# The last samples of a recommendation kernel multiplied singly, one head for the last quarter, and a small first index load

### What does this kernel compute?

```python
h = relu(dense_x @ bw1 + bb1)                       # 512 x 13 -> 256
x_bottom = relu(h @ bw2 + bb2)                      # 512 x 128
sparse_embs = emb_tables[field_idx, sparse_x]       # 26 rows of 128 for each sample, fp32
combined = concatenate([x_bottom[:, None, :], sparse_embs], axis=1)      # 512 x 27 x 128
interactions = einsum('bfd,bgd->bfg', combined, combined)
x_int = interactions[:, rows, cols]                 # the 351 pairs f < g
t = relu(concatenate([x_bottom, x_int]) @ tw1 + tb1)                     # 128
t = relu(t @ tw2 + tb2)                                                  # 64
return sigmoid(t @ tw3 + tb3)
```

### What does the change do?

The last group has six units, of 4, 3, 2, 2, 1 and 1 chunks. Its samples 0 to 31 are multiplied as before. `late_samples` gives the last four units samples 34 to 43, 44 to 53, 54 to 58 and 59 to 63; each goes to its own bank, one sample in a matmul (32 x 26), the last unit two at once. Samples 32 and 33 of that group are in none of these sets, so that their places in `pairs` keep what an earlier group left. The blocks are copied by ScalarE, but for half of the last set and 4 of the 16 places of samples 0 to 31, which are VectorE's. The two last heads are one of 128 samples. The first chunk's indices come by a load of their own (128 x 2 numbers, issued first), with their own three VectorE instructions. `keep_busy` stays ahead of transposes in groups 2, 4 and 6 alone, and three calls stand behind the last products.

```diff
-LAST_UNITS = UNITS[:3] + [(10, 12), (12, 13)]
+LAST_UNITS = UNITS[:2] + [(7, 9), (9, 11), (11, 12), (12, 13)]
+BUSY_GROUPS = (2, 4, 6)
-HEADS = [(0, TURN), (TURN, 2 * TURN), (2 * TURN, 3 * TURN), (3 * TURN, 3 * TURN + GROUP),
-         (3 * TURN + GROUP, BATCH)]
+HEADS = [(t * TURN, (t + 1) * TURN) for t in range(ROUNDS)]
+def samples_after(c1):
+    return c1 * P // SPARSE
+PLACES = [(s, j) for s in range(QUAD) for j in range(SPLIT)]
...
+        def late_samples(u):
+            b0 = max(samples_after(LAST_UNITS[u][0]), BATCH_QUADS * QUAD)
+            b1 = samples_after(LAST_UNITS[u][1])
+            bank = {2: products[1][:, 0:BANK], 3: products[1][:, BANK:2 * BANK],
+                    4: products[0][:, 0:BANK], 5: products[0][:, BANK:2 * BANK]}[u]
+            return b0, b1, bank
+        def take_late(copy, u, odd=None):
...
+            for j in range(SPLIT):
+                g0, g1 = j * PART, min((j + 1) * PART, SPARSE)
+                last = copy(dst[SLOT * j:SLOT * (j + 1), 0:g1 - g0, :], src[:, g0:g1, :])
...
+            sp.dma_start(first_raw[:, :], first_index_base).then_inc(first_loaded, 16)
             sp.dma_start(raw[:, :], index_base).then_inc(index_loaded, 16)
...
+            pool.wait_ge(first_ready, 1)
+            nc.gpsimd.indirect_dma_start(
+                rows[:, 0, :], None, table, bass.IndirectOffsetOnAxis(first_index[:, :], 0)
+            ).then_inc(gathered[0], 16)
...
+            dve.wait_ge(first_loaded, 16)
+            nc.vector.tensor_scalar(first_in[:, :], first_raw[:, 0:1], float(VOCAB - 1), float(-VOCAB),
+                                    ALU.min, ALU.max).then_inc(first_parts, 1)
+            nc.vector.tensor_scalar(first_wrap[:, :], first_raw[:, 0:1], 0.0, float(VOCAB),
+                                    ALU.is_lt, ALU.mult).then_inc(first_parts, 1)
+            dve.wait_ge(first_parts, 2)
+            nc.vector.scalar_tensor_tensor(first_index[:, :], first_in[:, :], first_raw[:, 1:2],
+                                           first_wrap[:, :], ALU.add, ALU.add).then_inc(first_ready, 1)
...
             fields_in(LAST, 1)
             fields_in(LAST, 2)
-            last_pairs_in(1, 0, (0, 1), 0, 2)
+            dve.wait_ge(multiplied, BATCHES * LAST + 1)
+            take_pairs(nc.vector.tensor_copy, LAST, 0, PLACES[:4]).then_inc(taken_dve[0], 1)
             fields_in(LAST, 3)
-            last_pairs_in(2, 1, (0,), 0, 1)
             fields_in(LAST, 4)
-            last_pairs_in(3, 1, (0, 1), 1, 2)
+            fields_in(LAST, 5)
+            dve.wait_ge(multiplied, BATCHES * LAST + 5)
+            take_late(nc.vector.tensor_copy, 5, 0).then_inc(taken_dve[1], 1)
...
+            take_pairs(nc.scalar.copy, LAST, 0, PLACES[4:]).then_inc(taken_act[0], 1)
+            act.wait_ge(multiplied, BATCHES * LAST + 2)
+            take_late(nc.scalar.copy, 2).then_inc(taken_act[1], 1)
...
+            relu1(ROUNDS - 1)
+            relu2(ROUNDS - 1)
+            sigmoid(ROUNDS - 1)
...
-                    if k > c0:
+                    if k > c0 and group in BUSY_GROUPS:
                         keep_busy(block_T, 1)
...
+            def multiply_late(u, step, first=0, last=GROUP):
...
+                for i in range(first, min(last, b1 - b0), step):
+                    n = min(step, b1 - b0 - i)
+                    some = fields[:, LAST * GROUP + b0 + i:LAST * GROUP + b0 + i + n, :]
+                    ins = nc.tensor.matmul(bank[0:n * SLOT, i * SPARSE:(i + n) * SPARSE], some,
+                                           some[:, :, 1:1 + SPARSE], start=True, stop=True)
...
             transposes(LAST, 1)
-            layer1(3)
             multiply(LAST, 1)
-            layer2(3)
             transposes(LAST, 2)
-            multiply(LAST, 2)
-            layer3(3)
-            transposes(LAST, 3)
+            pe.wait_ge(taken_dve[1], LAST)
+            pe.wait_ge(taken_act[1], LAST)
+            multiply_late(2, 1, 0, 6)
+            transposes(LAST, 3, 0, 1)
+            multiply_late(2, 1, 6)
+            transposes(LAST, 3, 1, 1)
+            multiply_late(3, 1, 0, 5)
             transposes(LAST, 4)
-            multiply(LAST, 3)
-            multiply(LAST, 4)
-            keep_busy(rows_T[0][:, 0:P], 4)
-            layer1(4)
-            layer2(4)
-            layer3(4)
+            multiply_late(3, 1, 5)
+            pe.wait_ge(taken_dve[0], GROUPS)
+            pe.wait_ge(taken_act[0], GROUPS)
+            multiply_late(4, 1)
+            transposes(LAST, 5)
+            multiply_late(5, 2)
+            keep_busy(top2_ps[:, 0:P], 3)
+            layer1(ROUNDS - 1)
+            layer2(ROUNDS - 1)
+            layer3(ROUNDS - 1)
```

More of the change, by code:

```diff
@@ L93, with dlrm @@
 WEIGHTS = TB3 + 1
-def dlrm(nc, index_base, dense_bw1, weights, pair_weights, table, out):
+def dlrm(nc, first_index_base, index_base, dense_bw1, weights, pair_weights, table, out):
     fp32, i32, u32 = mybir.dt.float32, mybir.dt.int32, mybir.dt.uint32
@@ L116, in dlrm @@
         top1_ps, top2_ps = ps("top1_ps", 1), ps("top2_ps", 1)
+        first_raw = sb("first_raw", [P, 2], i32)
+        first_wrap, first_in = sb("first_wrap", [P, 1], i32), sb("first_in", [P, 1], i32)
+        first_index = sb("first_index", [P, 1], u32)
         raw = sb("raw", [P, GROUPS * GROUP_CHUNKS + GROUP_CHUNKS], i32)
@@ L136, in dlrm @@
         gathered = [sem(f"gathered{c}") for c in range(GROUPS * GROUP_CHUNKS)]
+        first_loaded, first_parts, first_ready = sem("first_loaded"), sem("first_parts"), sem("first_ready")
         wrap_done, wrapped_done = sem("wrap_done"), sem("wrapped_done")
@@ L156, in unit_number, with take_pairs @@
             return NU * group + u
-        def take_pairs(copy, group, h, quadrants, b0=0, b1=BATCH_QUADS // BANK_QUADS):
+        def take_pairs(copy, group, h, places):
             src = products[h][:, :].rearrange("p (b c) -> p b c", c=BANK)[
@@ L165, in take_pairs @@
                 "p g (h b q s) -> p h s g b q", h=BATCHES, q=BANK_QUADS, s=QUAD)
[L166 to L170, removed]
+            for s, j in places:
+                g0, g1 = j * PART, min((j + 1) * PART, SPARSE)
+                last = copy(dst[SLOT * j:SLOT * (j + 1), h, s, 0:g1 - g0],
+                            src[SLOT * s:SLOT * (s + 1), s, g0:g1])
+            return last
+        def late_samples(u):
[5 more added lines that the diff above has]
+        def take_late(copy, u, odd=None):
+            b0, b1, bank = late_samples(u)
+            if odd is None:
+                src = bank[0:SLOT, 0:(b1 - b0) * SPARSE].rearrange("p (b g) -> p g b", g=SPARSE)
+                dst = pairs[:, :, GROUP + b0:GROUP + b1]
+            else:
+                n = (b1 - b0 + 1 - odd) // 2
+                src = bank[SLOT * odd:SLOT * (odd + 1), 0:n * 2 * SPARSE].rearrange(
+                    "p (d s g) -> p s g d", s=2, g=SPARSE)[:, odd]
+                dst = pairs[:, :, GROUP + b0 + odd:GROUP + b1:2]
+            for j in range(SPLIT):
+                g0, g1 = j * PART, min((j + 1) * PART, SPARSE)
+                last = copy(dst[SLOT * j:SLOT * (j + 1), 0:g1 - g0, :], src[:, g0:g1, :])
             return last
@@ L185, in _ @@
         def _(pool):
-            for c in range(GROUPS * GROUP_CHUNKS):
+            pool.wait_ge(first_ready, 1)
+            nc.gpsimd.indirect_dma_start(
+                rows[:, 0, :], None, table, bass.IndirectOffsetOnAxis(first_index[:, :], 0)
+            ).then_inc(gathered[0], 16)
+            for c in range(1, GROUPS * GROUP_CHUNKS):
                 group, k = divmod(c, GROUP_CHUNKS)
-                if c < 2:
-                    pool.wait_ge(index_ready, c + 1)
+                if c < 3:
+                    pool.wait_ge(index_ready, c)
                 if c >= 2 * LEAD:
@@ L234, in pairs_in @@
                 dve.wait_ge(multiplied, BATCHES * group + h + 1)
-                take_pairs(nc.vector.tensor_copy, group, h, (0, 1)).then_inc(taken_dve[h], 1)
+                take_pairs(nc.vector.tensor_copy, group, h, PLACES[:8]).then_inc(taken_dve[h], 1)
             fields_in(0, 0)
@@ L244, in _ @@
                 pairs_in(group, 1)
-            def last_pairs_in(n, h, quadrants, b0, b1):
-                dve.wait_ge(multiplied, BATCHES * LAST + n)
-                take_pairs(nc.vector.tensor_copy, LAST, h, quadrants, b0, b1).then_inc(taken_dve[h], 1)
             fields_in(LAST, 1)
             fields_in(LAST, 2)
-            last_pairs_in(1, 0, (0, 1), 0, 2)
+            dve.wait_ge(multiplied, BATCHES * LAST + 1)
+            take_pairs(nc.vector.tensor_copy, LAST, 0, PLACES[:4]).then_inc(taken_dve[0], 1)
             fields_in(LAST, 3)
-            last_pairs_in(2, 1, (0,), 0, 1)
             fields_in(LAST, 4)
-            last_pairs_in(3, 1, (0, 1), 1, 2)
+            fields_in(LAST, 5)
+            dve.wait_ge(multiplied, BATCHES * LAST + 5)
+            take_late(nc.vector.tensor_copy, 5, 0).then_inc(taken_dve[1], 1)
         @block.scalar
@@ L274, in pairs_in @@
```

(32 more changed lines are left out.)

### What did one profiled run look like?

One profiled execution on the slowest core, in us unless ns is written; L12 is line 12 of the kernel. 1 busy time (PEld: TensorE's weight loads), 2 busy tenths in 40 slices (PEclk: granted clock), 3 DMA queues, 4 the chain that ended last, 5 costly groups with the idle time before them and its releaser, 6 DMA issues.

```text
span 144.8 us, 1819 instructions
## 1 busy us (share of the span) xinstructions
PE 108.7 (75%) x618; PEld 88.2 (61%) x618; DVE 57.1 (39%) x223; ACT 42.2 (29%) x160; POOL 98.6 (68%) x108
## 2 busy tenths in 40 slices
PE   2996965895955976776658997666888977797772
PEld 1344854784944854754446985445768855796571
DVE  1802171261617162264416126534307144454740
ACT  4311050040505061042205035313205043237742
POOL 0777777777777777777777777777777777777000
PEclk9999599555699999789995599998557999689995
DMA  4522122222222122222212111222222211222000
GB/s 115 158 50 50 45 54 54 54 54 59 57 53 54 43 53 59 54 54 54 54 54 53 49 49 53 54 54 54 54 54 54 57 46 49 54 54 54 23 0 1
DMA packets 3797, 7.80 MB, mean 54 GB/s; under 512 B 1854, under 2 KB 1854, under 8 KB 3788
## 3 DMA queue, kind: packets, MB, share of 16 engines
q0 software_dynamic: 3328, 6.82, 18.6%
q1 hardware_dynamic: 434, 0.82, 2.0%
q10 hardware_dynamic: 26, 0.04, 0.1%
HBM read 7.67 MB, written 0.00 MB: 53 GB/s over the span
## 4 chain that ended last, share of the span: by engine, by line
POOL 31%; PE 31%; DMA 20%; issue 12%; DVE 3%; ACT 1%; DVEq 0%
POOL rows L192 31%; DMA rows<-table,row_index 18%; PE products L372 15%; PE rows_T L357 6%; PE top_ps L391 5%; PE rows_T L342 2%; DMA raw<-index_base 2%; DVE pairs L169 1%; PE top_ps L402 1%; DVE fields L227 1%; PE top_ps L384 1%; ACT top L281 1%; PE top_ps L409 1%; ACT top L288 0%; ACT probs L295 0%
## 5 line engine op out<-in xcount | busy, mean ns | idle before, releaser
L192 POOL DMA_INDIRECT rows<-table,row_index x104 | 98.4, 946 | 34.8 <-issue 26.8
L357 PE MATMUL rows_T<-w,rows 128*128 128x128 f32 x104 | 36.1, 349 | 28.3 <-DMA rows<-table,row_index 27.5
L169 ACT COPY pairs<-products 32x56 f32<-32x56 f32 (+3 forms) x140 | 33.1, 237 | 70.5 <-PE products L372 69.0
L227 DVE COPY fields<-rows_T 128x494 f32<-128x494 f32 (+6 forms) x83 | 22.3, 318 | 68.0 <-PE rows_T L357 67.6
L372 PE MATMUL products<-fields 128*128 128x104 f32 x256 | 42.4, 320 | 1.2 <-DVE fields L227 1.2
L357 PEld LDWEIGHTS rows_T<-w,rows 128*128 128x128 f32 x104 | 17.2, 165 | 40.7 <-DMA rows<-table,row_index 36.4
L372 PEld LDWEIGHTS products<-fields 128*128 128x128 f32 x256 | 40.0, 237 | 3.0 <-DVE fields L227 1.8
L169 DVE COPY pairs<-products 32x56 f32<-32x56 f32 (+3 forms) x132 | 31.3, 237 | 10.5 <-PE products L372 8.6
L342 PE MATMUL rows_T<-w 128*128 128x128 f32 x150 | 34.1, 320 | 0.0
L342 PEld LDWEIGHTS rows_T<-w 128*128 128x128 f32 x150 | 30.0, 249 | 0.6 <-issue 0.6
L391 PE MATMUL top_ps<-pairs,wp 128*128 128x128 f32 (+1 forms) x70 | 9.8, 287 | 0.8 <-DVE pairs L169 0.8
(11 more groups left out here) (16 smaller groups left out, 11.3 us busy)
## 6 DMA issues: line engine op xcount, KB each, us to landing
rows<-table,row_index POOLq DMA_INDIRECT x104, 2.5
wp<-pair_weights SPq DMA_DIRECT2D x1, 448.0 KB, 4.4
w<-weights SPq DMA_DIRECT2D x1, 291.5 KB, 2.9
raw<-index_base SPq DMA_DIRECT2D x1, 58.5 KB, 2.2
db<-dense_bw ACTq DMA_DIRECT2D x1, 39.0 KB
out<-probs SPq DMA_DIRECT2D x1, 2.0 KB
```

The source lines that it names most:

```text
L169: last = copy(dst[SLOT * j:SLOT * (j + 1), h, s, 0:g1 - g0, b0:b1], src[SLOT * s:SLOT * (s + 1), s, g0:g1, b0:b1])
L192: nc.gpsimd.indirect_dma_start(rows[:, c, :], None, table, bass.IndirectOffsetOnAxis(row_index[:, group, k:k + 1], 0)).then_inc(gathered[c ...
L227: ins = nc.vector.tensor_copy(fields[:, b:b + n, 1 + f:1 + f + nf], rows_T[v % 2][:, col:col + n * nf].rearrange("p (n f) -> p n f", f=nf))
L357: nc.tensor.transpose(block_T, rows[:, c, :], w[:, IDENT:IDENT + P]).then_inc(transposed, 1)
```

### How long did it take before?

| | |
|---|---|
| time, median of 3 runs | 146.22 us (146.18 to 146.33) |
| time of the profiled execution | 146.59 us |
| its span | 144.8 us |
| PE busy | 108.7 us (75%), 618 instructions |
| VectorE busy | 57.1 us (39%) |
| ScalarE busy | 42.2 us (29%) |
| GpSimd busy | 98.6 us (68%), 104 gathers of 946 ns with some 0.30 us between them |
| mean granted TensorE clock | 0.847 of full speed |
| granted clock, 130 to 141.3 us | 1.00 |

### What happened to the run time?

Run time went up by 2.0%.

The changed kernel takes 149.87 us, the median of 10 runs (147.85 to 150.34), against 146.27 us for the kernel before (10 runs, 145.73 to 147.56). The ratio is 1.0205, 95% interval 1.0158 to 1.0253: slower by some 2%.

The account below looks back on a forecast made before the run. GpSimd was taken to bound the kernel up to the last gather, then a serial tail. Layer 1 ending 2.2 us earlier gave near 144.0 us; an even chance of losing up to 1.9 to the clock made it 144.4, range 143.5 to 145.9.

Parts of the forecast that it names:

- The clock: Last group: with less TensorE work the granted clock may fall, about an even chance, giving back up to 1.9 us.
- The price at half clock: Tail: layer 1's 14 instructions take some 3.2 us against 1.75; with slower transposes, products, layers 2 and 3, up to 1.9.
- The gain at full clock: Tail: copies end near 137.2 instead of 139.2, layer 1 ends 2.2 us earlier, for a time near 144.0 us.
- the last transpose: Last unit's chunk: transposed near 135.1 us; no other VectorE copies in front, so fields are complete near 135.8.
- The start: Kernel start: a small index load and shorter instruction series bring the first gather, and all 104, some 0.3 us forward.
- Layer 1 of 128 columns costs as much as one of 64: Tail: layer 1's 14 instructions take about 1.75 us with 128 or 64 columns at the full clock.
- Copies, and ScalarE keeping up: Tail: four copies on each engine at about 0.2 us; ScalarE, with nearly all earlier blocks, should just keep up.
- strongest way to end slower: Last group: low clock throughout, with ScalarE 0.8 us behind in its 12 + 16 copies, gives 146.7 us; slower overall 0.06.
- Fewer unread matmuls in groups 0 to 5 buy nothing: Groups 0 to 5: removing unread matmuls gains nothing, as TensorE does not hold GpSimd back.

### Why was the prediction wrong?

**Main cause.** The changed kernel loses its time because TensorE runs at 1.2 GHz through the tail. Granted clock from 132 to 140 us: 1.00 before, 0.50 after. With unread matmuls put back in all eight groups the clock there stayed at 0.50 and the kernel took 149.28 us, 1.66% over the kernel before (0.95 to 2.37%); with 16 more of them in the last group, where TensorE waited anyway, the clock was 1.00 until layer 1 was over and the kernel took 145.89 us against 145.87 us, ratio 0.9984 (0.9954 to 1.0015). Nothing else differs between these two kernels; they ran on two chips, each beside the kernel before. Why the clock falls, in terms of how much work TensorE needs, stays open.

**The clock: named, and given too small a weight.** The prediction took an even chance that the clock would fall in part or in full, priced the fall at up to 1.9 us, and let it stand in the forecast of 144.4 us with 0.4 us over the 144.0 us of the full clock. The step that failed is this chance together with its price. The clock fell in the profile of the changed kernel and in those of three kernels made from it: with the unread matmuls back in all groups, with them back in all but the last, and with the last transposes moved ahead. The profile of before showed what the chance hung on: from 128 us on the clock was 1.00, TensorE worked without a gap from 128 to 132 us, and the diff took out of just these four microseconds the layer 1 of a head (14 instructions, 1.69 us) and unread matmuls. The Trainium skill, "TensorE: Matmul & The Clock Gate", section "What's actually happening", says that the throttled clock is the default and that activity releases it. The traces of the two kernels that kept the clock, the one before and the one with the 16 matmuls, agree: both were busy without a gap from 128 to 132 us and stayed at 1.00 to the end of layer 1, and the changed kernel, which had gaps there, fell. One execution does not: the kernel before with unread matmuls in groups 2, 4 and 6 alone, profiled at 150.12 us, had TensorE busy without a gap from 126 to 134 us and stayed at 0.50 until 142 us. So activity in this stretch explains the pairs here, and is not the whole rule.

The price at half clock is read from the two kernels that differ by the 16 matmuls alone, profiled at 149.03 and 145.82 us. The last transpose comes at 137.01 instead of 136.05 (0.96 us); from there to the end of the last products 1.83 instead of 1.39 (0.44 us); from there to the start of layer 1's pair matmuls 1.82 instead of 1.12 (0.70 us); these 14 take 2.85 instead of 1.74 (1.11 us). That is 3.21 us, and the two spans differ by 3.2 (147.2 and 144.0). The prediction had 1.45 us of its 1.9 for layer 1 (3.2 against 1.75) and 0.45 us for all else; measured are 1.11 for layer 1, in which the clock rose again behind 142 us, and 2.10 for what stands before it. Its 3.2 us for 14 instructions does not come out of its row, as six in 1.47 us make 3.4, but it is near what was measured: in the execution of 150.12 us an earlier head's 14 took 3.18 us at 0.50 throughout.

The third of these terms was in no forecast: the three unread matmuls behind the last products, meant to hold the clock, take 1.65 us at half clock and outlast the copies they stand beside. In the changed kernel the copies end at 139.40 and the pair matmuls of layer 1 begin at 140.46, 1.06 us after their inputs were there; at the full clock it is 0.37 us (138.19 and 138.56).

The changed kernel's own profile (148.12 us) has the terms 0.75, 0.45, 0.70 and 0.38 us, together 2.28; layer 1 is cheaper in it as the clock rose again behind 141 us. It is a quick execution, and most runs of the changed kernel took 149.2 to 150.0 us. Were the clock to rise as late in them as in the execution of 149.03 us, layer 1 would account for 0.7 us of their extra 1.8, by estimate (2.85 against 2.12); the rest is open, as none of them has a profile.

**The gain at full clock: wrong term, the last transpose.** The prediction had layer 1 end 2.2 us earlier if the clock held, near 139.0, for 144.0 us. With the clock at 1.00 it ended at 140.30, 0.9 us earlier than in the profile of before, and the time was 145.89 us, the same as before and already the top of the range. The prediction freed VectorE ahead of the last chunk, which is right, and put the transpose at 135.1. It did not follow TensorE's own queue. There the last transpose stands behind the single-sample products of the five samples that the chunk before it completes. These wait for the copy of that chunk's fields (134.75 transposed, 135.08 to 135.50 copied, 135.65 multiplied), so the last transpose came at 136.05, 0.95 us late. Most of what is left is the 0.37 us by which the unread matmuls and the matmul on `fields` that opens layer 1 outlast the copies; the sum had layer 1 start when the copies end. The tail was also read from a profile of 146.59 us: the median of the kernel before beside the run with the 16 matmuls was 145.87 us, 0.7 us under it, which takes up most of the 0.9 us; where the quicker executions win it is not shown. Moving the last transposes ahead in the queue gave 148.75 us at half clock (ratio 1.0121, 1.0049 to 1.0193, against 1.0205 for the whole change); at the full clock it was not run.

All kernels made from the changed one leave the products of samples 32 and 33 of the last group out. By estimate these are four instructions of some 47 ns at full clock (12 took 0.56 us), 0.2 us of TensorE's work, so the equal time at full clock is that of a kernel that does slightly less.

**The start: right in kind, smaller at the first gather.** The prediction gave the small index load and its three instructions 0.3 us for all gathers alike. Measured: 0.18 us at the first gather, 0.36 us at the last; where the difference arises was not followed. The load itself won 0.06 us, 2.12 against 2.18 for 58 times the bytes, and the three instructions the other 0.12. The Trainium skill, "DMA: Bandwidth & Descriptors", section "Anatomy of one DMA — SWDGE (gpsimd) path", puts a fixed cost of about 2.0 us on a DMA of the gather's kind; these two loads, of another kind, come out alike, with 2.12 us for 1 KB and 2.18 us for 58.5 KB.

**Layer 1 of 128 columns costs as much as one of 64: right.** 1.74 us at the full clock against 1.75.

**Copies, and ScalarE keeping up: right.** The last copies took 0.72 us against 1.67 us, and ScalarE was free 0.35 us before the last products at the full clock and 0.81 us before them in the changed kernel. The forecast's strongest way to end slower, the low clock together with a late ScalarE at 146.7 us, had the clock right and ScalarE wrong.

**Fewer unread matmuls in groups 0 to 5 buy nothing: right as far as it went.** GpSimd's gathers kept their pace of 1.25 us at half clock too. But leaving them out has a cost that the prediction did not charge: in the kernel before, leaving the same matmuls out in groups 0, 1, 3, 5 and 7 gave a ratio of 1.0076 (1.0019 to 1.0133) from the five quicker of ten runs, and a median of 149.06 us over all ten.

**Which part of the change takes the clock** is only partly split. Leaving out the unread matmuls alone cost 0.76% (0.19 to 1.33%) in the quicker half of its runs and 1.8% over all. Making one head of the last two alone cost 0.50% (0.07 to 0.93%), and the one profile of it, of a long execution, has the clock fall at 134 us. The small products alone were not run.

### What carries over to other kernels?

When a change takes TensorE work out of the stretch ahead of a serial tail, read the granted clock of that stretch and what holds it there before pricing the tail; real work that looks like an extra head may be what keeps the clock at 2.4 GHz. Price the tail twice, at both clocks, and follow the queue of every engine in it: a transpose queued behind products that wait for another engine's copy is as late as that copy. Filler matmuls belong where the engine waits ahead of the tail; set right in front of its last stage they cost time once the clock has fallen.

### What did the runs show of the hardware?

The granted clock fell with no long gap on TensorE. In the changed kernel no wait of TensorE between 127 and 132 us was longer than 1.0 us, and the clock was at 0.50 from 132 us on; busy times of 1.55 to 2.0 us in each 2 us at that clock did not bring it back until 141 us. At full clock, 1.22 us of 2 did not lose it in the kernel before (132 to 134 us). Being busy was not enough in one other case: in the profile of the kernel before with few unread matmuls, an execution of 150.12 us, PE was busy all the time from 126 to 134 us at 0.50 and the clock stayed there until 142 us. What makes the difference is open.

The small matmuls suffer less from the half clock than the large ones: 12 instructions of 32 x 26 took 0.56 us at full clock and 0.81 us at half, a factor of 1.45, where the six of 128 x 128 behind the last products took 0.94 and 1.65 us, a factor of 1.8.
